# Order of the value maximum, the magnitudes and GpSimd's two tasks in a context projection

## The edit

VectorE takes the running maximum of a block in the tick in which it has floored it, and no longer two ticks later. ScalarE writes the magnitudes before it writes the scale. GpSimd rounds the keys of a block first and subtracts the low part of a later block's context second, both in the second tick of a block; the first low part keeps its place.

```diff
@@ vector
         if n % QC == 0 and 0 <= n // QC - 1 < NG:
             floored(n // QC - 1)
-        if n % QC == 2 and 0 <= n // QC - 1 < NG:
             values_top(n // QC - 1)
@@ gpsimd
         q, part = divmod(n, QC)
-        if part == 0 and q + 1 < NG:
-            if q == 0:
-
-                pool.wait_ge(sem["c_lo"], 1)
-            context_lo(q + 1)
+        if n == 0:
+            pool.wait_ge(sem["c_lo"], 1)
+            context_lo(1)
         if part == 1 and 0 <= q - 1 < NG:
             rounded(q - 1)
+        if part == 1 and q and q + 1 < NG:
+            context_lo(q + 1)
@@ scalar
         if part == 1 and 0 <= q - 1 < NG:
+            size(q - 1)
             scale(q - 1)
-            size(q - 1)
```

## The program it belongs to

```python
kv = (cond @ Wkv + bkv).reshape(1, -1, 2, H, hd)
k, v = (kv[:, :, 0], kv[:, :, 1])
k = jnp.transpose(k, (0, 2, 1, 3))
v = jnp.transpose(v, (0, 2, 1, 3))
def _fq_sym(x, axis):
    s = jnp.maximum(jnp.max(jnp.abs(x), axis=axis, keepdims=True) / 127.0, 1e-08)
    q = jnp.clip(jnp.round(x / s), -127.0, 127.0) * s
    return x + jax.lax.stop_gradient(q - x)
k = _fq_sym(k, axis=-1)
v = _fq_sym(v, axis=2)
```

## Baseline

| | before |
|---|---|
| median of three runs | 659.71 us |
| profiled execution: its own time | 659.23 us |
| profiled execution: span of the slowest core | 657.4 us |
| spans of the eight cores | 648.6 to 657.4 us |
| busy: TensorE, VectorE, ScalarE, GpSimd | 83%, 71%, 47%, 29% |
| L1059 TensorE matmul of the projection | 576 times, 411 ns |
| L908 VectorE bias addition | 96 times, 674 ns |
| L915 VectorE running maximum | 24 times, 2366 ns |
| L920 VectorE largest key magnitudes | 24 times, 1220 ns |
| L958 GpSimd low part | 23 times, 2378 ns |
| L966 GpSimd rounding of the keys | 24 times, 1997 ns |

### Its profile

The page is one execution under the profiler, slowest core; times in us unless marked ns, Lnnn a source line. Parts: engine busy times, 40 slices in busy tenths (PEclk is TensorE's granted clock), DMA queues, the critical chain, the costliest instruction groups (busy, mean ns, idle before and its releaser), DMA issues. The chain is left out here.

```text
span 657.4 us, 9812 instructions; the slowest of 8 cores (648.6 to 657.4 us)
## 1 busy us (share of the span) xinstructions
PE 542.8 (83%) x3489; PEld 364.7 (55%) x3489; DVE 464.6 (71%) x897; ACT 306.0 (47%) x498; POOL 193.3 (29%) x106
## 2 busy tenths in 40 slices
PE   3897899999988998188598675788689966999888
PEld 2365566555556676026466454666667623788624
DVE  3579868854599999588499785697658565786051
ACT  1225342431334453209589774799536374443021
POOL 0344533241245564137400247200033243000000
PEclk9899999999999999557799997798879995799899
DMA  8946436976255774346709975300140102940000
GB/s 236 300 153 175 135 94 148 319 227 213 72 135 162 220 207 121 102 127 176 224 12 239 241 194 136 128 2 1 32 173 1 64 1 68 307 189 1 1 1 3
DMA packets 66232, 87.79 MB, mean 134 GB/s; under 512 B 5580, under 2 KB 54027, under 8 KB 65928
## 3 DMA queue, kind: packets, MB, share of 16 engines
q1 hardware_dynamic: 66184, 87.17, 45.9%
HBM read 70.96 MB, written 16.19 MB: 133 GB/s over the span
## 5 line engine op out<-in xcount | busy, mean ns | idle before, releaser
L1059 PE MATMUL kv_ps<-kv_wp,kv_cp 128*125 128x512 f32 x576 | 152.5, 411 | 12.3 <-DVE kv_cp L894 11.0
L1279 DVE CUSTOM_DVE_ANT_0 qa_t<-qa_ps,key_scale 112x1024 f32<-112x1024 f32 x96 | 112.5, 1192 | 29.9 <-PE qa_ps L1202 29.7
L1059 PEld LDWEIGHTS kv_ps<-kv_wp,kv_cp 128*125 128x125 f32 x576 | 104.6, 191 | 41.9 <-issue 16.7
L1379 ACT ACTIVATE qa_r<-qa_t,qa_bias,q_scale 112x2048 f16<-112x2048 f32 (+1 forms) x48 | 98.2, 2046 | 18.6 <-DVE qa_bias L1290 18.3
L1202 PE MATMUL qa_ps<-key_int,q_block 128*112 128x512 bf16 x192 | 68.3, 445 | 20.3 <-PEq L799 9.3
L958 POOL TENSOR_TENSOR kv_cp<-kv_ct,kv_cp 128x1000 fp32r<-128x1000 f32 x23 | 54.6, 2378 | 96.5 <-ACT kv_cp L991 96.5
L1185 POOL TENSOR_TENSOR qa_vh<-place,v_over 128x1536 f16<-128x1536 f32 (+1 forms) x16 | 53.3, 3351 | 87.7 <-PE qa_pv_ps L1228 58.8
L908 DVE TENSOR_TENSOR kv_kv<-kv_ps,kv_bias 125x512 f32<-125x512 f32 x96 | 63.8, 674 | 19.0 <-PE kv_ps L1059 18.7
L1228 PE MATMUL qa_pv_ps<-qa_rT,qa_vh 128*128 128x112 f16 x752 | 55.8, 223 | 19.5 <-POOL qa_vh L1185 13.1
L1214 PEld LDWEIGHTS qa_pt<-qa_ident_h,qa_r 112*128 112x128 f16 x752 | 49.1, 105 | 35.6 <-ACT qa_r L1379 16.0
L1214 PE MATMUL qa_pt<-qa_ident_h,qa_r 112*128 112x112 f16 x752 | 58.3, 226 | 10.3 <-ACT qa_r L1379 8.5
(11 more groups left out here) (327 smaller groups left out, 829.0 us busy)
## 6 DMA issues: line engine op xcount, KB each, us to landing
kv_ct<-in_ctxT SPq DMA_DIRECT2D x24, 500.0 KB, 6.8
v_dram<-kv_kv SPq DMA_DIRECT2D x24, 448.0 KB
place<-v_dram SPq DMA_DIRECT2D x14, 768.0 KB, 6.7
key_scale<-in_L1w SPq DMA_DIRECT2D x4, 1536.0 KB, 10.9
key_scale<-scales_dram SPq DMA_DIRECT2D x12, 437.5 KB
key_scale<-scales_dram SPq DMA_DIRECT2D x11, 448.0 KB
place<-in_L1w SPq DMA_DIRECT2D x2, 1536.0 KB, 18.0
place<-in_L3w SPq DMA_DIRECT2D x2, 1536.0 KB, 17.1
```

The source lines that it names most:

```text
L1059: last = pe.matmul(self.ps[0:CH, m % KV_BANKS, :], self.cp[:, q % 2, x, k, c * CH:(c + 1) * CH], self.wp[:, y, k, :], start=((k, x, y) == ...
L1279: dve.tensor_tensor_reduce(out=t[:, piece % TSLOTS, at:at + m], in0=ps[:, n % 2, 0:m], in1=core.key_scale[0:TR, u * UNIT:u * UNIT + m], sc ...
L1379: act.activation(r[:, piece % RSLOTS, 0:m], t[:, piece % TSLOTS, 0:m], ACT.Exp, bias=bias[:, i % 2:i % 2 + 1], scale=core.q_scale[:, i:i + ...
```

## Expected

VectorE bounded the lone projection before; a two-block chain through GpSimd's late low part would bound it after. Plus 4 us there, plus 2 us early and about 3 us sooner at the end sum to plus 3 us: 662.5 us, 656 to 668 us.

## Timing with the edit

Slower: a run takes 2.5% more time than it did.

The changed kernel took 677.33 us (median; 672.62 to 683.87), the kernel before beside it 658.34 us. The ratio is 1.0254 with a 95% interval of 1.0217 to 1.029: slower by about 17 us, outside the forecast range of 656 to 668 us. Now and then an execution of any version, the kernel before too, runs a few per cent longer at a lower granted clock; the ratios here leave such executions out.

The account below looks back on a forecast made before the run.

Parts of the forecast that it names:

- The maximum shrinks from 2.6 to 1.2 us once it no longer overlaps the rounding: Lone projection: running maximum ahead of GpSimd's rounding takes 1.2 us, not 2.63 us; VectorE gets back 1.4 us per block.
- From the floor to the reciprocal it is 2.04 us, plus 1.2 us for the maximum, with nothing between: VectorE's terms in the two-block chain of the lone projection: 2.04 us from floor to reciprocal and 1.2 us for the maximum.
- GpSimd's late low part closes a chain over two blocks, 15.0 us, and TensorE waits for it: Lone projection: low part behind the rounding makes 7.5 us per block against about 7.06 us; plus 4 us over eight blocks.
- Plus 2 us in the early stages: Some early-stage blocks start 3.2 to 4.5 us after their rounding began, where 5.6 us is needed; plus 2 us after slack.
- The end comes 3 us sooner, since VectorE no longer trails: Last block, without a next context: VectorE no longer trails TensorE, so the maximum over all partitions starts about 3 us sooner.
- The rival that the prediction named: TensorE's order leaves slack for the late low part; blocks at 6.3 us, shorter tail, 652 us; chance of faster 0.18.
- VectorE's release: Lone projection: VectorE gets back 1.4 us per block from the shorter maximum and would need 5.5 us, TensorE about 6.3 us.

Follow-up runs that it names:

- neither half: Changed kernel with GpSimd's low part back ahead of the rounding: 679.85 us, ratio 1.0299; kernel before with only GpSimd's rounding first, low part second: ratio 1.0354.

## Review

### Why the prediction was wrong

The prediction said 662.5 us, slower by about 3 us; measured were 677.3 us, slower by about 17 us by the ratio. The direction was right and the size was not.

**Main cause.** VectorE's early running maximum waits for ScalarE's magnitudes. In the changed kernel ScalarE writes them behind the write-out of the previous keys and the high part of the next context; the write-out waits for TensorE's turn, and that for GpSimd's rounding, which waits for the reciprocal, which now stands behind the maximum. With the magnitudes moved ahead of the write-out, and all else as changed, the kernel took 664.06 us, a ratio of 1.0045 (1.0012 to 1.0078) in place of 1.0254: 2.1 of the 2.5 per cent. The stretch in which the projection runs alone took 89.3 us in place of 98.8 us. With GpSimd's order undone alone the kernel stayed at a ratio of 1.0299 (1.0268 to 1.033).

Point by point:

- *The maximum shrinks from 2.6 to 1.2 us once it no longer overlaps the rounding.* Right: 1.22 us in all 24 blocks.
- *From the floor to the reciprocal it is 2.04 us, plus 1.2 us for the maximum, with nothing between.* This is the step that failed. It took the magnitudes as ready. On core 4 the 3.24 us of this sum were 3.99 us, with 0.76 us of wait for the magnitudes in it. Most blocks of the lone projection had 0.77 us of it, and on the four slowest cores every second block had 1.77 us; over the whole projection it was 20.9 us on the fastest core and 24.1 us on the slowest. In the kernel before, the maximum came one chunk after the reciprocal and waited for ScalarE once, 0.4 us; moving it forward used that slack up. The change also moves the magnitudes on ScalarE, and I costed the maximum on VectorE only.
- *GpSimd's late low part closes a chain over two blocks, 15.0 us, and TensorE waits for it.* Right in kind and size: with the magnitudes early it measured 14.9 us, and with them late 15.8 us on a core with full clock (231.50 to 247.26 us), which is the 15.0 us plus the 0.76 us wait. With the magnitudes early the lone projection took 89.3 us against 85.9 us before.
- *The clock was not in the sum at all.* TensorE's waits before a block grew from none to 1.2 and 1.7 us, and on six of the eight cores the granted clock was below full in the lone projection, at 0.88 to 0.98. With throw-away matmuls in these waits, every core had full clock and took 93.0 us where the mean was 98.8 us. Only core 4 and core 1 kept full clock unaided, at 93.8 and 93.9 us.
- *Plus 2 us in the early stages.* The mean is 2.3 us, but no run shows that it arose as I reckoned it, from blocks that start too soon after their rounding. Core 3 was 2.5 us ahead of the kernel before at the experts' first matmuls of the second layer and lost it from 119 us on, when VectorE waited 2.13 us for the magnitudes and TensorE then 2.96 us for VectorE. That wait is not the main part of it either: with the magnitudes ahead of the write-outs it is gone, and the early stages still took 194.7 us, 1.8 us more than before. The cause of these 1.8 us stays open.
- *The end comes 3 us sooner, since VectorE no longer trails.* The path was wrong. VectorE did finish sooner: its last fold of the maximum ended 6.45 us after TensorE's last matmul of the projection, where it had been 9.4 us, on all eight cores. But the maximum over all partitions did not follow it. It began 5.6 to 6.7 us after the end of GpSimd's own last rounding, before and after, and that end came only 1.0 us sooner. From the last block's first matmul to the attention stage it was 24.05 us before and 23.19 us after on core 4, a gain of 0.9 us. What GpSimd does in those 5.6 us the profile does not show.

In the lone projection the 12.9 us per core (mean) thus come apart, in this order of adding. The early maximum and the late low part, with the magnitudes in time, cost 3.4 us (89.3 less 85.9 us). The wait for the magnitudes at full clock adds 3.7 us (93.0 less 89.3 us). The clock adds 5.8 us (98.8 less 93.0 us), or 5.0 us if one counts from the 93.8 us of the two cores that kept it unaided. The last two go together: with the magnitudes early, TensorE's waits soon settled at about 1 us (up to 1.8 us in the first blocks), and the clock stayed at 0.98 to 1.00. The late low part costs this much only where the magnitudes are in time: with them late, the order with the low part ahead took 101.1 us, no less than the 98.8 us of the change.

The rival that the prediction named, a kernel at 652 us with blocks at TensorE's 6.3 us, needs VectorE's release to be worth something. With the low part back ahead of the rounding and the magnitudes ahead of the write-outs, so that only the early maximum was left, the kernel took 664.21 us, a ratio of 1.005 (1.0006 to 1.0095), and its lone projection 85.2 us, 0.7 us less than before. VectorE's full row was not a limit that could be lifted alone: GpSimd's rounding still began 4.6 us after a block's first matmul, now behind the low part and not behind the reciprocal.

What stays open: why cores 1 and 4 kept full clock with the same waits, and why the early stages were about 5 us longer when the early maximum met the low part in its old place, with the magnitudes late or early (198.4 us both times, against 192.9 us).

### What to carry to other kernels

When an operation is moved forward, price what it reads, not only what it takes: find the producer on its engine, and follow that engine's order back to what it waits for. If the trail leads back to the operation that you moved, it is a ring, and its sum is the new period. An engine that is full in a stretch need not be the only limit there: undo its load in a sum and look which ring comes next, before counting the gain. Undoing one half of a reordering need not show what it costs. Here neither half was better alone (ratios 1.030 and 1.035, against 1.025 for the whole, with intervals that overlap), and one more edit on the whole change, the magnitudes moved ahead, showed the cause. So test a change also whole with one more edit, and not only in halves.

### What the runs showed of the hardware

- VectorE's maximum over two SBUF operands and GpSimd's operations take turns and do not share. A maximum alone took 1.22 us; started 0.9 us into a low part of 2.35 us it took 2.52 us, to 1.1 us after that one's end. The other way round, the low part took 3.28 us where the maximum had come first. In the kernel before, a bias addition (one operand in PSUM) and the reduction of the key magnitudes kept their 0.69 and 1.22 us beside a low part. The Trainium skill, SBUF — State Buffer, section "SBUF: two separate sides", calls the pair of ports that the two share an exclusive lock, which whoever comes first holds for the whole instruction; it counts VectorE operations with two SBUF inputs among those that take it. These rows agree.
- Waits of 1.7 to 1.8 us in front of a block were followed by a clock below full on six of eight cores (0.87 on core 3 over 62 us). With matmuls in them it was 1.00 on all. Two cores kept full clock with the same waits, and why is open. With GpSimd's low part ahead of the rounding, TensorE stood still longer in sum (it was busy for 52 to 54 of 70 us, against 56 to 60 us in the changed kernel), but in waits of at most 1.4 us in steady running, and the clock was 1.00 on all eight cores. The Trainium skill, TensorE: Matmul & The Clock Gate, section "What's actually happening", says that the slow state is the default and that activity lifts it; the run with the waits filled agrees.
- The maximum over all partitions on GpSimd takes 1.08 us, but in every one of the seven kernels it started 5.4 to 6.7 us after the end of GpSimd's last operation before it. Its input had been ready for 3.3 to 4.4 us in the kernel before and for 5.3 to 6.4 us in the changed one.
- The eight cores run the same program, yet the lone projection took 93.8 to 103.6 us on them; before the change they lay within 1.0 us. A change that adds short waits on TensorE can cost the slowest core, and so the metric, more than the mean: the mean of the spans rose by 14.4 us, the slowest one by 17.9 us.
